# A hybrid model's mixer input: gate columns without taps on TensorE, low half and inverse root on GpSimd, bias rows padded to 128

**Trace summary.** How to read it: one execution, slowest core, us unless ns; L and a number is a source line. 1 busy time by engine, 2 the same in 40 slices (tenths; PEclk the granted TensorE clock), 3 DMA queues, 4 the chain that set the end, 5 groups by cost and what they waited for, 6 DMA issues and landing times. The chain is left out here.

```text
span 1212.7 us, 21473 instructions
## 1 busy us (share of the span) xinstructions
PE 1031.1 (85%) x6798; PEld 845.5 (70%) x6798; DVE 912.3 (75%) x2601; ACT 687.2 (57%) x1190; POOL 377.9 (31%) x341
## 2 busy tenths in 40 slices
PE   3999987777726998299999999999999999439994
PEld 2878877666715776178888888888888888327773
DVE  6676528958836998466788888888988877738994
ACT  1434355437726999265555555555565654129993
POOL 0000000005770666401123222323233332313777
PEclk9999998978757999699999999999999999659998
DMA  5438919954315335200000111111111000242231
GB/s 133 107 84 161 189 22 195 177 173 126 100 34 187 116 96 169 69 18 4 15 16 29 31 33 33 33 31 31 31 31 31 21 21 21 65 155 92 86 92 46
DMA packets 117619, 94.11 MB, mean 78 GB/s; under 512 B 8536, under 2 KB 104648, under 8 KB 117570
## 3 DMA queue, kind: packets, MB, share of 16 engines
q1 hardware_dynamic: 108252, 80.45, 26.6%
q0 software_dynamic: 8192, 11.90, 3.1%
q10 hardware_dynamic: 1126, 1.14, 0.3%
HBM read 64.15 MB, written 34.47 MB: 81 GB/s over the span
## 5 line engine op out<-in xcount | busy, mean ns | idle before, releaser
L1613 POOL TENSOR_TENSOR b_sf<-b_h,b_sk 128x512 f32<-128x512 f32 x64 | 88.0, 1375 | 351.8 <-DVE b_h L1852 351.7
L1639 PE MATMUL b_pH<-b_xih,b_Wh_high 128*128 128x512 f32 x256 | 103.6, 405 | 0.0
L1411 DVE TENSOR_TENSOR e_htl<-e_hf,e_hth 128x512 fp32r<-128x512 f32 x128 | 86.3, 690 | 18.4 <-ACT e_hth L1360 18.3
L1639 PE MATMUL b_pZ<-b_xih,b_Wz_high 128*128 128x512 f32 x256 | 99.9, 390 | 0.0
L1639 PE MATMUL b_pH<-b_xih,b_Wh_low 128*128 128x512 f32 x256 | 99.9, 390 | 0.0
L1639 PE MATMUL b_pZ<-b_xih,b_Wz_low 128*128 128x512 f32 x256 | 99.8, 390 | 0.0
L1639 PE MATMUL b_pH<-b_xil,b_Wh_high 128*128 128x512 f32 x256 | 99.7, 389 | 0.0
L1639 PE MATMUL b_pZ<-b_xil,b_Wz_high 128*128 128x512 f32 x256 | 99.7, 389 | 0.0
L1359 ACT ACTIVATE e_hf<-e_pH,cols 128x512 f32<-128x512 f32 x128 | 92.8, 725 | 6.8 <-PE e_pH L1289 6.6
L1275 POOL DMA_INDIRECT out<-e_o,e_token x64 | 78.1, 1220 | 58.2 <-DVE e_o L1421 41.1
L1275 POOL DMA_INDIRECT x<-e_o,e_token x64 | 75.1, 1174 | 61.3 <-DVE e_o L1421 44.5
(11 more groups left out here) (304 smaller groups left out, 2905.6 us busy)
## 6 DMA issues: line engine op xcount, KB each, us to landing
toep<-filt_rows SPq DMA_DIRECT2D x8, 1408.0 KB, 10.6
slots<-empty SPq DMA_DIRECT2D x8, 1056.0 KB, 13.9
w1f<-in_L_ffn_W SPq DMA_DIRECT2D x32, 256.0 KB, 3.2
w2f<-in_L_ffn_W SPq DMA_DIRECT2D x32, 256.0 KB, 2.9
e_rows<-slots SPq DMA_DIRECT2D x2, 3696.0 KB, 14.2
toep<-filt_rows SPq DMA_DIRECT2D x8, 736.0 KB, 8.8
U<-in_L_attn_a_u SPq DMA_DIRECT2D x8, 512.0 KB, 4.3
o_rows<-in_L_attn_a_u SPq DMA_DIRECT2D x8, 512.0 KB, 4.5
```

The costliest lines, as they stand in the source:

```text
L1411: nc.vector.tensor_tensor(HT[1][:, par, k, :], HF[:, k, :], f32(HT[0][:, par, k, :]), ALU.subtract).then_inc(h_low, 1)
L1613: pool.tensor_tensor(SF[:, m, :], H[:, par, m, :], SK[:, par, m, :], ALU.add).then_inc(s_done, 1)
L1639: last = pe.matmul(dst, w[i], x[j], start=start and n == 0, stop=stop and n == len(PARTS) - 1)
```

**Timings so far.**

| what | before |
|---|---|
| median of 3 runs | 1217.1 us (1214.04 to 1218.58) |
| the profiled execution's own time | 1214.52 us |
| its span, mean granted TensorE clock | 1212.7 us, 0.925 |
| busy, whole span: PE, DVE, ACT, POOL | 1031.1, 912.3, 687.2, 377.9 us |
| busy from 66 to 82 us: PE, DVE, ACT, POOL | 16.00, 10.14, 5.93, 0.00 us, clock 1.00 |
| busy from 180 to 240 us: PE, DVE, ACT, POOL | 44.56, 53.94, 31.43, 0.00 us, clock 0.89 |

**Computes.**

```python
def mixer(u, w_in, b_in, sf_w, sf_b, ...):
    up = (u @ w_in + b_in).transpose(0, 2, 1)              # (8, 384, 1024)
    uc = depthwise_conv(up, sf_w, taps=3, causal) + sf_b   # one filter of three taps a channel
    x0, x1, v = split(uc, 3, axis=1)
    k = implicit_filter(...)                               # three layers of sin(freq * (z @ w + b))
    v = v * x1
    y = irfft(rfft(v) * rfft(k))                           # long convolution, filter of 512
    v = y + v * filt_bias
    return (v * x0).transpose(0, 2, 1) @ w_out + b_out
```

**Modification.** The weights of the gate columns are no longer multiplied by their taps: TensorE makes the plain product once, ScalarE scales it by the newest tap and adds the bias, and VectorE adds the two older taps from PSUM. GpSimd takes the low half of the signal and the inverse root of the variance (a power of -0.5, in place of three Newton steps on VectorE). The bias operands have 128 rows in place of 35, and 128 in place of 65 in the mixer output. The order in the batch changes: the next batch's transposes come between the two halves of the rows, and two of the four early ring fills are made in the next block.

```diff
-BROWS = 35
+EARLY = 2
+BROWS = 128
...
+def row_moments(nc, ch, st, sm):
+
+    ch.wait()
+    minus, total, tmp, var = (sm[:, k, :] for k in range(4))
+    ch.step(nc.vector.tensor_tensor(minus, st[:, :, 1], st[:, :, 4], ALU.add))
+    ch.step(nc.vector.tensor_tensor(tmp, st[:, :, 1], st[:, :, 4], ALU.subtract))
+    ch.link(nc.vector.scalar_tensor_tensor(var, st[:, :, 2], D * EPS, st[:, :, 5], ALU.add, ALU.add))
+    ch.step(nc.vector.tensor_scalar(minus, minus, -0.5, None, ALU.mult))
+    ch.link(nc.vector.scalar_tensor_tensor(tmp, tmp, 0.25, tmp, ALU.mult, ALU.mult))
+    ch.step(nc.vector.scalar_tensor_tensor(var, var, 1.0 / D, tmp, ALU.mult, ALU.add))
...
-    ROWS3 = 2 * (P // 4) + 1
+    ROWS3 = P
...
-            XNT, W = sb1("XNT", [P, 2, 2, L + 2], F32R), sb1("W", [P, 2, 3, 3 * D], F32R)
+            XNT, W = sb1("XNT", [P, 2, 2, L + 2], F32R), sb1("W", [P, 2, D + 3 * TC], F32R)
...
+                def root(b):
+
+                    pool.wait_ge(n_chain, (b + 1) * row_moments_steps(TB))
+                    if b:
+                        pool.wait_ge(xn_ready, 2 * b)
+                    pool.tensor_tensor(sm[:, 1, :], sm[:, 3, :], power[:].broadcast_to([P, TB]), ALU.pow).then_inc(rooted, 1)
+                    pool.wait_ge(rooted, 2 * b + 1)
+                    pool.tensor_tensor(sm[:, 2, :], sm[:, 0, :], sm[:, 1, :], ALU.mult).then_inc(rooted, 1)
+
+                def signal_low(b, h):
+                    pool.wait_ge(vhi_ready, 2 * b + h + 1)
+                    pool.tensor_tensor(VT[:, 1, HT * h:HT * h + HT, b, :], VV[:],
+                                       VT[:, 0, HT * h:HT * h + HT, b, :], ALU.subtract).then_inc(vlo_ready, 1)
+
+                pool.wait_ge(zeroed, 5)
+                root(0)
+                root(1)
+                for b in range(B):
+                    signal_low(b, 0)
+                    if b + 2 < B:
+                        root(b + 2)
+                    signal_low(b, 1)
+                pool.wait_ge(vlo_ready, 2 * B)
...
-                                last = pe.matmul(to, XNT[:, b % 2, xp, P * j + k:P * j + k + P], W[:, wp, k, D:3 * D],
+                                last = pe.matmul(to, XNT[:, b % 2, xp, P * j + k:P * j + k + P],
+                                                 W[:, wp, D + TC * k:D + TC * k + TC],
                                                  start=False, stop=k == 2 and (xp, wp) == PARTS[-1])
                     last.then_inc(half_ps, 1)
 
                 def columns_half(b, h):
 
                     if b:
-                        pe.wait_ge(x0_done, 2 * b + h - 1)
-                    for k in range(3):
-                        for xp, wp in PARTS:
-                            last = pe.matmul(pX0[:, FREE * h:FREE * h + FREE], W[:, wp, k, 0:D],
-                                             XNT[:, b % 2, xp, FREE * h + k:FREE * h + k + FREE],
-                                             start=k == 0 and (xp, wp) == PARTS[0], stop=k == 2 and (xp, wp) == PARTS[-1])
+                        pe.wait_ge(x0_taps, 2 * b)
+                    for xp, wp in PARTS:
+                        last = pe.matmul(pX0[:, FREE * h:FREE * h + FREE], W[:, wp, 0:D],
+                                         XNT[:, b % 2, xp, FREE * h + 2:FREE * h + 2 + FREE],
+                                         start=(xp, wp) == PARTS[0], stop=(xp, wp) == PARTS[-1])
                     last.then_inc(x0_ps, 1)
...
                     rows_half(b, 0)
-                    rows_half(b, 1)
                     if b + 1 < B:
                         if b in (1, 2):
                             pe.wait_ge(fl_chain, ARG_STEPS * b + 1)
                         if b == 3:
                             pe.wait_ge(fl_chain, ARG_STEPS * 3 + 1)
                         transpose_x(b + 1)
+                    rows_half(b, 1)
...
-                                   bias=edge[:, 0, 0:1]).then_inc(x0_done, 1)
+                                   scale=sfw[:, 0, 2:3], bias=edge[:, 0, 0:1]).then_inc(x0_done, 1)
...
+                    first_factor(b, 0)
+                    if b + 1 < B:
+                        for h in range(2):
+                            columns_high(b + 1, h)
+                    signal_high(b, 0)
                     if b < 3:
                         filter_sin(b)
-                    first_factor(b, 0)
-                    signal_high(b, 0)
                     first_factor(b, 1)
-                    if b + 1 < B:
-                        columns_high(b + 1, 0)
                     signal_high(b, 1)
-                    if b + 1 < B:
-                        columns_high(b + 1, 1)
...
+                def gate_taps(b):
+
+                    dve.wait_ge(x0_done, 2 * b + 2)
+                    for k in (1, 0):
+                        n = 2 - k
+                        if n == 2:
+                            dve.wait_ge(x0_taps, 2 * b + 1)
+                        at = X0T[:, b * L + n:b * L + L]
+                        nc.vector.scalar_tensor_tensor(at, pX0[:, 0:L - n], sfw[:, 0, k:k + 1], at, ALU.mult, ALU.add
+                                                       ).then_inc(x0_taps, 1)
...
+                    nc.vector.tensor_copy(W3[:, 0:D], w_in[:, 0:D])
                     for k in range(3):
-                        last = nc.vector.tensor_tensor(W3[:, k, :], w_in, sf_all[:, :, k], ALU.mult)
+                        last = nc.vector.tensor_tensor(W3V[:, k, :], w_in[:, D:3 * D], sf_all[:, D:3 * D, k], ALU.mult)
...
+                    if b:
+                        gate_taps(b - 1)
                     signal(b, 0)
-                    ch = sums(b + 2) if b + 2 < B else None
-                    signal_low(b, 0)
-                    if b >= B - RING:
-                        fill_toeplitz(dve, b - (B - RING))
+                    if b + 1 < B:
+                        for h in range(2):
+                            columns_low(b + 1, h)
+                    if b + 2 < B:
+                        stats(b + 2, sums(b + 2))
                     signal(b, 1)
-                    if b + 1 < B:
-                        columns_low(b + 1, 0)
-                    signal_low(b, 1)
-                    if b + 1 < B:
-                        columns_low(b + 1, 1)
-                    if ch:
-                        stats(b + 2, ch)
+                    if b >= B - EARLY:
+                        fill_toeplitz(dve, b - (B - EARLY))
+                gate_taps(B - 1)
...
-                for g in range(RING, NG):
+                for g in range(EARLY, NG):
```

More of the change, by code:

```diff
@@ L160, in row_stats_end, with row_moments_steps @@
     ch.link(nc.vector.scalar_tensor_tensor(var, mean, -1.0, rstd, ALU.mult, ALU.mult))
+def row_moments(nc, ch, st, sm):
[7 more added lines that the diff above has]
+    ch.step(nc.vector.scalar_tensor_tensor(var, var, 1.0 / D, tmp, ALU.mult, ALU.add))
+def row_moments_steps(n):
+    return n + 6
 def row_stats_steps(n):
@@ L670, in build_mixer @@
             sm = sb1("sm", [P, 4, TB])
+            power = sb1("power", [P, 1])
             early = VT[:].rearrange("p h j b d -> p (h j b d)").bitcast(F32)
             sf_all = early[:, 0:9 * D].rearrange("p (c k) -> p c k", k=3)
-            W3 = early[:, 9 * D:18 * D].rearrange("p (k c) -> p k c", k=3)
+            W3 = early[:, 9 * D:9 * D + D + 3 * TC]
+            W3V = W3[:, D:D + 3 * TC].rearrange("p (k c) -> p k c", k=3)
             w_in = early[:, 18 * D:21 * D]
@@ L679, in build_mixer @@
             colv = early[:, at:at + 2 * BROWS].rearrange("p (g k) -> p g k", g=2)
-            bound = early[:, at + 2 * BROWS:at + 2 * BROWS + 10].rearrange("p (k g) -> p k g", g=2)
+            at += 2 * BROWS
+            bound = early[:, at:at + 10].rearrange("p (k g) -> p k g", g=2)
             diag = early[:, at + P:at + P + P // 2].bitcast(BF16)
@@ L701, in build_mixer @@
             u_landed = [sem1("u_landed0"), sem1("u_landed1")]
-            weigh_chain, diag_ready, w3_ready, parts_ready, edge_ready = (sem1(n) for n in (
-                "weigh_chain", "diag_ready", "w3_ready", "parts_ready", "edge_ready"))
+            weigh_chain, w3_ready, parts_ready = (sem1(n) for n in ("weigh_chain", "w3_ready", "parts_ready"))
+            TAPPED, DIAG, EDGES, EDGE_COLS, SCALED = 1, 2, 3, 4, 5
+            x0_taps, rooted = sem1("x0_taps"), sem1("rooted")
             COLS_PS, WEIGHTS_PS, ROW_PS, EDGES_PS = 1, 2, 3, 4
@@ L765, in _ @@
                 pool.memset(f32(XNT[:, :, :, 0:2]), 0.0).then_inc(zeroed, 1)
+                pool.memset(power[:], -0.5).then_inc(zeroed, 1)
+                def root(b):
[18 more added lines that the diff above has]
+                pool.wait_ge(vlo_ready, 2 * B)
             @block.tensor
@@ L818, in _ @@
                 filter_layer(0, pX0)
-                pe.wait_ge(diag_ready, 1)
+                pe.wait_ge(w3_ready, DIAG)
                 pe.matmul(pV[:, FREE:FREE + D], keep["tables"]["ones16"][:], diag, start=True, stop=True).then_inc(prep_ps, 1)
```

(34 more changed lines are left out.)

**Predicted.** TensorE, never idle between batches, was taken to bound the mixer input. Gate columns -23, bias padding -11, last taps +2.7 and hand-over +1 gave about -30 us, so 1187 us, between 1179 and 1200.

**After the run.** Change in run time: -3.3%.

The changed kernel takes 1176.8 us (median of 4 runs, 1176.3 to 1178.1) against 1217.3 us before (1214.0 to 1218.6): a ratio of 0.9673, 95% interval 0.9652 to 0.9694. That is 40.6 us less by the medians. The profiled execution of after took 1178.13 us (span 1176.3 us), the slowest of its four, and that of before 1214.52 us, near its fastest, so the two traces account for 36.4 us of it. The mean granted TensorE clock is 0.918 (0.925 before). Busy over the span: PE 986.1, DVE 909.3, ACT 687.4, POOL 417.9 us.

The account below looks back on a forecast made before the run.

Parts of the forecast that it names:

- the price of a bias matmul with 35 rows: Mixer input, TensorE: padding each of 64 bias matmuls to 128 rows saves 0.17 us, 11 us in all.
- The gate columns: twelve fewer matmuls at 0.24 us, 23 us: Mixer input, TensorE: 18 gate-column matmuls a batch become 6, saving 2.9 us a batch, 23 us in eight.
- VectorE keeps up in a batch of 14 us: Mixer input: VectorE gains two taps of about 1.28 us, loses inverse root and low half (0.69 us); the batch has room.
- Only the last taps stand alone at the end, +2.7 us: End of the mixer input: only the last batch's taps on VectorE are exposed, adding 2.7 us.
- The two moved ring fills cost nothing: Behind the mixer input: two 2.82 us fills fall into VectorE's 15.2 us wait for a transfer, costing nothing.
- The hand-over at the start, +1 us: Start of the mixer input: a longer hand-over adds 1 us.
- The rival, a cross-engine chain that stalls TensorE in each batch by 4 us: Mixer input: VectorE, ScalarE, GpSimd, ScalarE chain stalls TensorE over 4 us a batch, eating all 34 us; 1222 us; no chance given.

**Why the prediction was right in direction and too small in size.**

The forecast was 1187 us in a range of 1179 to 1200 us; 1176.8 us was measured, below that range. Direction and bound were right: TensorE held the mixer input, and taking work off it shortened the kernel. The size was off by a quarter: 30 us forecast, 40.6 us measured.

- **Main cause.** Two parts of the change made the kernel faster, and they nearly add up: with the bias rows of the mixer input at 128 and nothing else changed the kernel took 1189.6 us against 1215.4 us (25.9 us less), and with everything but this padding 1199.0 us (16.4 us less). The padding is the larger part, though it touches one matmul in ten.
- **The step that failed: the price of a bias matmul with 35 rows.** The prediction read that it holds TensorE for 0.31 us and that the nine behind it take 1.25 us, 0.14 us each; so padding it was put at 0.17 us a tile and 11 us in all. The nine were taken as undisturbed, and their mean as the pace that a full bias matmul would have. They were not. In the kernel before the small matmul starts 0.21 us behind the last of the nine (69.41 and 69.62 us), the next one 0.31 us behind it, and the second of the nine 0.22 us behind the first; with the padding all of these gaps are 0.12 us, the even pace. So ten matmuls take 1.18 us in place of 1.56 us: 0.38 us on each of 64 tiles, 24 us; measured, 25.9 us. This one term, too small by 13 us, more than covers the 10 us by which the forecast missed; the tail and one batch below took some of it back.
- **How few rows are too few.** With 64 rows the kernel stayed at 1216.5 us and 1.57 us a tile, with 96 rows it took 1190.3 us and 1.18 us. The step lies above 64 and at or below 96. The Trainium skill's "TensorEngine Tiling (Array Packing)", section "Tiling Modes", lists row tiles of 32, 64 or 128 rows, and its "Key Properties" say that switching the mode drains TensorE. The four row counts (35, 64, 96 and 128) fit that rule if a matmul of up to 64 rows counts as a mode of its own. What the records show is that the small matmul's weight load no longer runs ahead of it; that it is a drain was not seen by itself.
- **The gate columns: twelve fewer matmuls at 0.24 us, 23 us.** Right in the batches. The gate columns take 1.48 us in place of 4.37 us, and without the padding the batches are 2.7 us shorter each, 22 us in eight. No run has this part alone: GpSimd's share and the new order came with it.
- **VectorE keeps up in a batch of 14 us.** Right but for a wait of 0.9 us in the first batch and one of 2.5 us in the fifth. Most batches came to 11.7 to 13 us, and the fourth has the filter's rows and two taps one after the other on VectorE, so TensorE waited 2.5 us for the next normalized rows and then ran at a granted clock of 0.50; the fifth batch took 16.0 us. With those taps cut to 8 columns it took 12.4 us. The change without the padding has no such wait: its batches of 15 us leave VectorE the room. So about 4 us of the gain were given back.
- **Only the last taps stand alone at the end, +2.7 us.** The tail behind TensorE's last gate columns grew by 4.8 us. 2.6 us are the taps, 1.7 us ScalarE's scaling of the gate columns: its end lay 0.7 us behind TensorE's before, and lies 2.5 us behind now that those matmuls take 1.5 us in place of 4.3 us and cover less of it. The last 0.4 us are the ring fill in front of the taps; with that fill moved away no more than that came back in the trace.
- **The two moved ring fills cost nothing.** VectorE still waited 7.3 us for the first transfer of the convolution block. But the stretch from the first gather to the last convolution matmul is 1.2 us longer, and VectorE waited 3.5 us in it for later transfers, against 1.2 us before. Whether the one comes from the other, no run shows.
- **The hand-over at the start, +1 us.** The prediction gave no row for it. It was 1.0 us shorter instead. The traces suggest why: the weights to be scaled and split are 896 columns in place of 1152, and the power on GpSimd with its product takes 2.1 us where the Newton steps took 2.2 us. This was not run by itself.
- **The rival, a cross-engine chain that stalls TensorE in each batch by 4 us,** did not happen but for the fifth batch, which lost about that much.

**What to carry to other kernels.**

Read the pace of pipelined matmuls from single starts in the middle of a group, never from a group that has an odd matmul at either end: its price sits on both neighbours. In a chain of 128-row matmuls try a small one (bias rows, an indicator) with 96 or 128 rows, filled up with zeros: here that alone took the kernel from 1215.4 to 1190.3 and 1189.6 us. When TensorE's share of a stage falls by a third, look at the one batch that carries extra work and at the stage's last batch: they are where the next engine shows.

**What the runs showed of the hardware.**

- An fp32r matmul of 35 or 64 rows and 256 columns between matmuls of 128 rows takes 0.38 us by its record, and a tile of ten with it 1.56 us; one of 96 or 128 rows takes 0.28 us, and the tile 1.18 us.
- In the mixer output the bf16 bias matmul had 65 rows before and 128 after, and padding moved nothing: at a granted clock of 0.50 to 0.58 the next matmul starts 0.43 us behind it in both (258.73 to 259.16 us before, 231.65 to 232.08 us after), and the stretch behind the convolution is the same 963.6 us. So 65 rows cost no more than 128 here; no run has fewer in bf16.
- GpSimd's low half takes 1.15 to 1.31 us in most batches but 3.13 us beside VectorE's 16-bit ring fill of 2.82 us, and 1.15 us once the fill is moved. VectorE's four normalizations take 1.92 us beside a GpSimd low half, and 1.11 us otherwise. The Trainium skill's "SBUF — State Buffer", section "SBUF: two separate sides", says that VectorE (in certain operations) and GpSimd share a pair of ports under an exclusive lock, so that the second to come waits; these numbers agree with that.
- GpSimd's power costs 1.65 us for 128x8 values.
